# Self-attention with its reciprocal sums applied to the value products, and another order of the work behind it

## The chip, the cores and the metric

The kernel runs on the 8 cores of one Trainium2 chip. Each core computes two of the 16 batches, alone: nothing is exchanged. The metric is the device time of the slowest core, in microseconds (us), and lower is better. The engines are TensorE (PE), VectorE (DVE), ScalarE (ACT), GpSimd (Pool) and SyncE (SP), which issues all transfers. Each works through its own list of instructions in order and waits on semaphores.

## The reference

The program is a small decoder of one attention layer with two attentions, a mixture of experts, a second cross-attention and a second mixture. What the change touches is the first attention (causal self-attention of 56 rows, 16 heads of 32 columns) and what follows it:

```
q, k, v = einsum(xn, wq), einsum(yn, wk), einsum(yn, wv)
a = softmax(einsum('bhsd,bhtd->bhst', q, k) * D ** -0.5)
a = a * mask                       # after the softmax
o = einsum('bhst,bhtd->bhsd', a, v)
x_out = x + o @ li1_w + li1_b
h = gelu(_ln(x_out, ln3_g, ln3_b) @ li2_w + li2_b)
return x_out + h @ li3_w + li3_b
```

The second attention takes its keys and values from a context of 1500 rows with 64 columns, which is layer-normalised first.

## The kernel before

One core holds its 2 x 56 = 112 rows on partitions. The order on every engine is written out by hand in the block at the end of the program. Helpers stand for stages: `sa` is the self-attention, `sa_out` its output projection, `ln3a` the layer norm behind it, `ff1` and `ff1_out` the hidden layer with Gelu, `ln2` and `ln_x2` two layer norms, `xl0` the folded weights and queries of the cross-attention, `xa0` that attention itself.

In `sa`, the scores of all heads lie in two halves of 8 heads, 120 partitions x 448 columns each. VectorE takes the maximum and subtracts it, ScalarE applies the exponential (L380). `dve_normalise` (L416) then sums each half (L421), inverts the sums (L423) and divides the half (L427). `pe_turn` (L343) waits for the divided half and transposes it (L347), `dve_mask` copies it out of PSUM times the causal mask (L439), and `pe_values` (L352) multiplies by the values in 64 small matmuls (L359). `act_values` (L390) copies the two results to `oT` (L394), on which `sa_out` waits. Project's eight matmuls are L241, and its VectorE base addition L224. A layer norm is statistics (L165, L166), variance (L168), a power on Pool (L184) and the normalised tile (L178), which TensorE turns (L190) and ScalarE copies (L199).

The class `Background` holds work for the second attention that is dealt out between these stages: jobs in the order `kkkkyyykkyyyvvvvvv`. A key job (k) is one matmul of 500 columns in two passes (L510) and a ScalarE copy (L537). A context job (y) turns four context tiles (L527 from the context's first batch, L520 from the second, whose tiles are written twice side by side so that one transpose serves both halves). The context's own layer norm runs beside it: VectorE's sum (L577) and mean (L578), Pool's subtraction (`pool_centre`, L583), ScalarE's square (L587), VectorE's variance (L592, L593), Pool's power of 12 columns (L598), and the scaling on VectorE in three parts (`dve_scale`, L607) or on Pool (L613). Pool doubles the second batch (L620).

`xl0.pe_fold` (L931) multiplies the query and key weights of one of four chunks, copied by ScalarE (L946). `xl0.pe_queries` (L978) makes the queries from it, ScalarE and VectorE split them (L993, L1001), and Pool casts the upper half (L1008). Then `xa0.pe_first_max` (L664) and VectorE's maximum over 1500 columns (L830) run for four blocks of the first unit. The attention's steady work starts with L698. `keep_clock` (L112) issues matmuls on constants (L116) where TensorE would wait; nothing reads their results.

## Time and profile before

| | us |
|---|---|
| median of three runs (199.97 to 200.04) | 200.03 |
| the profiled execution | 199.79 |
| its span, slowest core | 198.0 |
| spans of the 8 cores | 197.5 to 198.0 |
| PE busy | 187.2 (95%) |
| ACT busy | 113.1 (57%) |
| DVE busy | 108.6 (55%) |
| POOL busy | 54.8 (28%) |

All times from the trace are counted from the start of the span of core 0. The profiled execution's own time is 1.8 us more than its span. The granted clock of TensorE is 1.00 on all cores (0.999 on one). Busy shares are those of the whole program; the change touches the stretch from about 15 to 43 us.

### The profile page before, as it was taken

The page shows a single profiled execution, that of the slowest core. Times are in us where ns is not written, and L with a number is a line of the kernel's source. Part 1 is how long each engine was busy: PE and PEld are TensorE (multiplying, and loading weights), DVE is VectorE, ACT ScalarE, POOL GpSimd, SP SyncE. Part 2 cuts the span into 40 slices and gives each one's busy share as a digit, 9 for nine tenths or more (in the row PEclk, how much of TensorE's full clock was granted, in tenths as well). Part 3 has the DMA queues.
Part 4 walks back from the last instruction along what each step waited for, and adds up shares of the span by engine and source line. Part 5 has one row for each costly group of instructions (what it writes and reads, how often), then busy time and mean ns, then how long its engine had stood idle before and what let it go on. Part 6 is the DMA issues. An engine that isn't in the chain of part 4 may idle for free.

```text
span 198.0 us, 4174 instructions; the slowest of 8 cores (197.5 to 198.0 us)
## 1 busy us (share of the span) xinstructions
PE 187.2 (95%) x1655; PEld 142.8 (72%) x1655; DVE 108.6 (55%) x241; ACT 113.1 (57%) x278; POOL 54.8 (28%) x58
## 2 busy tenths in 40 slices
PE   8999999989999999999988999989999998989995
PEld 8956667746666645655477999877778786769994
DVE  5269777997576664202062442288988883132421
ACT  2145798247776465764434656423776868843662
POOL 5640655740399980000021300160000010104000
PEclk9999999999999999999999999999999999999999
DMA  6999970000000999949950000599100000000000
GB/s 127 292 253 288 360 157 4 2 0 0 3 2 0 233 195 218 201 87 298 318 236 3 2 0 3 177 311 314 50 0 3 0 3 5 0 3 0 3 0 12
DMA packets 3874, 20.61 MB, mean 104 GB/s; under 512 B 577, under 2 KB 1061, under 8 KB 2831
## 3 DMA queue, kind: packets, MB, share of 16 engines
q1 hardware_dynamic: 3855, 20.35, 37.9%
q8 instruction: 13, 0.21, 0.4%
q14 instruction: 6, 0.05, 0.1%
HBM read 15.68 MB, written 0.06 MB: 79 GB/s over the span
## 4 chain that ended last, share of the span: by engine, by line
PE 75%; DVE 14%; ACT 4%; issue 3%; POOL 3%; DVEq 0%; ACTq 0%; POOLq 0%
PE ps L1050 10%; PE ps L698 8%; PE ps L1338 7%; PE ps L1329 7%; PE ps L116 7%; PE ps L1043 6%; PE ps L1044 5%; PE ps L1252 5%; PE ps L1238 4%; DVE xa_MX L830 2%; DVE xa_MP L841 2%; PE ps L514 2%; PE ps L664 1%; PE ps L241 1%; POOL bg_stat L598 1%
## 5 line engine op out<-in xcount | busy, mean ns | idle before, releaser
L806 ACT ACTIVATE arena<-ps 125x448 f32<-125x448 f32 x96 | 47.8, 543 | 20.9 <-PE ps L1044 13.2
L841 DVE TENSOR_REDUCE xa_MP<-ps 112x1 f32<-112x500 f32 (+1 forms) x66 | 41.2, 673 | 16.3 <-PE ps L698 15.8
L1365 ACT ACTIVATE arena<-ps,consts 128x112 f32<-128x112 f32 x64 | 17.2, 358 | 11.9 <-PE ps L1338 11.9
L184 POOL TENSOR_TENSOR ln_rstd<-ln_var,minus_half 112x1 f32<-112x1 f32 x9 | 5.1, 568 | 59.5 <-DVE ln_var L168 59.5
L116 PE MATMUL ps<-minus_half 128*128 128x128 f32 x132 | 20.4, 306 | 0.9 <-POOL euler L1597 0.9
L1050 PE MATMUL ps<-arena,ytw 125*64 125x448 f32 x96 | 20.7, 552 | 0.0
L116 PEld LDWEIGHTS ps<-minus_half 128*128 128x128 f32 x132 | 19.0, 221 | 1.7 <-POOL euler L1597 0.9
L1043 PE MATMUL ps<-Q,YH 128*125 128x448 f32 x48 | 19.0, 396 | 0.0
L1238 PEld LDWEIGHTS ps<-Q,KS 128*125 128x125 f32 x96 | 15.6, 186 | 4.7 <-issue 1.8
L1238 PE MATMUL ps<-Q,KS 128*125 128x224 f32 x96 | 18.3, 284 | 0.7 <-ACT arena L806 0.4
L1044 PE MATMUL ps<-QM,YLM 128*125 128x448 f32 x48 | 17.5, 366 | 0.0
L1338 PE MATMUL ps<-xnT,W 128*128 128x112 f32 x128 | 16.8, 277 | 0.0
L1329 PE MATMUL ps<-W,arena 128*112 128x128 f32 x128 | 16.3, 273 | 0.0
L1338 PEld LDWEIGHTS ps<-xnT,W 128*128 128x128 f32 x128 | 15.4, 192 | 0.3
L698 PE MATMUL ps<-KS,Q 128*112 128x500 f32 x36 | 14.7, 416 | 0.4 <-ACT V L541 0.4
L1329 PEld LDWEIGHTS ps<-W,arena 128*112 128x112 f32 x128 | 14.8, 177 | 0.0
L1043 PEld LDWEIGHTS ps<-Q,YH 128*125 128x125 f32 x48 | 8.9, 185 | 7.5 <-issue 5.6
L830 DVE TENSOR_REDUCE xa_MX<-ps 128x1 f32<-128x1500 f32 (+1 forms) x8 | 13.3, 1707 | 0.7 <-PE ps L664 0.7
L1418 DVE SCALAR_TENSOR_TENSOR X<-ps,gate,X 112x128 f32<-112x128 f32 x16 | 5.6, 351 | 14.6 <-PE ps L1329 14.3
L1252 PE MATMUL ps<-arena,V 125*32 125x112 f32 x384 | 11.9, 262 | 0.3 <-ACT arena L806 0.3
L1050 PEld LDWEIGHTS ps<-arena,ytw 125*64 125x64 f32 x96 | 5.8, 136 | 8.6 <-issue 5.2
L698 PE MATMUL ps<-YH,Q 128*128 128x500 f32 x30 | 11.8, 403 | 0.0
(176 smaller groups left out, 291.8 us busy)
## 6 DMA issues: line engine op xcount, KB each, us to landing
W<-in_w SPq DMA_DIRECT2D x4, 2048.0 KB
KS<-W SPq DMA_DIRECT2D x12, 375.0 KB, 6.9
arena<-in_a SPq DMA_DIRECT2D x2, 512.0 KB, 10.6
arena<-in_a SPq DMA_DIRECT2D x1, 1024.0 KB, 8.0
arena<-in_a SPq DMA_DIRECT2D x3, 256.0 KB, 8.8
V<-in_fold SPq DMA_DIRECT2D x1, 768.0 KB, 14.1
arena<-in_ctxT SPq DMA_DIRECT2D x1, 750.0 KB, 10.6
arena<-in_ctx SPq DMA_DIRECT2D x1, 672.0 KB
```

What stands on the lines that cost most here:

```text
L116: self.nc.tensor.matmul(self.ps[:, bank, 0:128], some, some, start=True, stop=True, skip_group_check=True)
L698: nc.tensor.matmul(K.ps[0:self.layer.BLOCK, self.MAX_BANKS[n % len(self.MAX_BANKS)], 0:KC], rows, keys, start=True, stop=True).then_inc(se ...
L806: nc.scalar.activation(K.PT[:, st % 2, i, :], K.ps[0:TT, self.SCORE_BANKS[n % len(self.SCORE_BANKS)], 0:UC], ACT.Exp, scale=self.scale).th ...
L830: nc.vector.tensor_reduce(K.xa_MX[rows, b:b + 1], K.ps[rows, bank:bank + NKC, 0:KC], axis=AX.XY, op=ALU.max).then_inc(self.first_max, 1)
L841: nc.vector.tensor_reduce(K.xa_MP[rows, i:i + 1], K.ps[rows, self.MAX_BANKS[n % len(self.MAX_BANKS)], 0:KC], axis=AX.X, op=ALU.max).then_i ...
L1043: nc.tensor.matmul(out, K.YH[:, keys], K.Q[:, cols], start=True, stop=False)
L1044: return nc.tensor.matmul(out, K.YLM[:, keys], K.QM[:, cols], start=False, stop=True)
L1050: last = nc.tensor.matmul(bank[64 * j:64 * j + 64, 0:UC], self.K.ytw[:, NTT * u + t + j, :], pt[:, j, :], start=t == 0, stop=t == NTT - 2, ...
L1238: last = nc.tensor.matmul(out[:, self.GC * g:self.GC * g + self.GC], K.KS[:, 2 * G + g, KEYS * u + TT * t:KEYS * u + TT * t + TT], K.Q[:, ...
L1252: last = nc.tensor.matmul(bank[32 * q:32 * q + 32, 0:cols], self.K.v1[:, VW * (n + q):VW * (n + q) + 32], pt[:, j, cols * q:cols * q + col ...
L1329: last = nc.tensor.matmul(ps[0:T, bank, 0:CH], K.hT[:, e % 2, f, :], self.W2[:, e, f, :], start=f == 0, stop=f == NF - 1)
L1338: last = nc.tensor.matmul(ps[:, self.H_BANKS[e % 2], T * f:T * f + T], self.W1[:, e, 128 * f:128 * f + 128], self.xT, start=True, stop=Tru ...
```

## The change

The exponentials are turned as they are, undivided. VectorE sums both halves and inverts all 16 sums at once. Pool widens the reciprocals from 120x16 to 120x512 (each repeated over its head's 32 columns, in the place of the used keys), TensorE turns them in four transposes into the bank of the first values, and ScalarE copies them out to the place of the used queries. VectorE, in place of ScalarE, copies the value products out and multiplies them by these turned reciprocals.

Behind it the order differs. Two transposes stand right behind the value projection, the key jobs are dealt out one at a time, and the dummy matmuls there go. The third context job of the first batch becomes a job of transposes on doubled tiles, which VectorE writes doubled; Pool copies the single form back later and doubles the second batch as before. On Pool the power of `ln3a` stands ahead of the second subtraction. The fourth fold stands behind the first two score blocks, into another bank, and the Exp table load behind the second query chunk; the Gelu table load stands between two key jobs.

```diff
@@ -284,7 +284,7 @@
     D = 32
-    Q_BANK, K_BANK, V_BANKS, O_BANKS = 7, 0, (4, 5), (2, 3)
+    Q_BANK, K_BANK, V_BANKS, O_BANKS, R_BANK = 7, 0, (4, 5), (2, 3), 4
@@ -295,10 +295,14 @@
         self.sc_done, self.sub_done, self.exp_done = s("sa_scores_done"), s("sa_sub_done"), s("sa_exp_done")
-        self.sum_done, self.normed = s("sa_sum_done"), s("sa_normed")
+        self.sum_done, self.recip_done = s("sa_sum_done"), s("sa_recip_done")
+        self.r_wide, self.r_done, self.r_copied = s("sa_recip_wide"), s("sa_recip_turned"), s("sa_recip_copied")
...
         self.QS, self.KS, self.YS, self.VS, self.E, self.AT = buffers
+        self.RT = self.QS.rearrange("p c t -> p (c t)")[:, 0:480].rearrange("p (c t) -> p c t", c=4)
+        self.RW = self.KS.rearrange("p c u t -> p (c u t)")[0:120, 0:512].rearrange("p (h d) -> p h d", h=HEADS)
@@ -342,12 +346,22 @@
     def pe_turn(self, pe, b):
         nc, ps = self.K.nc, self.K.ps
-        pe.wait_ge(self.normed, b + 1)
+        pe.wait_ge(self.exp_done, b + 1)
...
             last = nc.tensor.transpose(ps[:, 2 + b, 120 * (g % 4):120 * (g % 4) + 120],
                                        self.E[0:120, 2 * g:2 * g + 2, :].rearrange("p h t -> p (h t)"),
                                        self.K.ident[0:120, 0:120])
         last.then_inc(self.tr_done, 1)
+    def pe_recip(self, pe):
+        nc, K = self.K.nc, self.K
+        pe.wait_ge(self.v_copied, 1)
+        pe.wait_ge(self.r_wide, 1)
+        for c in range(4):
+            last = nc.tensor.transpose(K.ps[:, self.R_BANK, 120 * c:120 * c + 120],
+                                       self.RW[:, 4 * c:4 * c + 4, :].rearrange("p h d -> p (h d)"), K.ident[0:120, 0:120])
+        last.then_inc(self.r_done, 1)
@@ -387,12 +401,19 @@
-    def act_values(self, act):
+    def act_recip(self, act):
+        act.wait_ge(self.r_done, 1)
+        self.K.nc.scalar.copy(self.RT, self.K.ps[:, self.R_BANK, 0:480].rearrange("p (c t) -> p c t", c=4)).then_inc(self.r_copied, 1)
+    def dve_values(self, dve):
         nc, ps = self.K.nc, self.K.ps
+        dve.wait_ge(self.r_copied, 1)
         for u in range(NB):
-            act.wait_ge(self.o_done, u + 1)
-            nc.scalar.copy(self.oT[:, :, SQ * u:SQ * u + SQ],
-                           ps[:, self.O_BANKS[u], 0:4 * SQ].rearrange("p (c s) -> p c s", c=4)).then_inc(self.o_copied, 1)
+            dve.wait_ge(self.o_done, u + 1)
+            nc.vector.tensor_tensor(self.oT[:, :, SQ * u:SQ * u + SQ],
+                                    ps[:, self.O_BANKS[u], 0:4 * SQ].rearrange("p (c s) -> p c s", c=4),
+                                    self.RT[:, :, 64 * u:64 * u + SQ], ALU.mult).then_inc(self.o_copied, 1)
@@ -413,23 +434,17 @@
-    def dve_normalise(self, dve, o):
+    def dve_sums(self, dve):
         nc = self.K.nc
-        def total(b):
-            t = self.SM[0:120, 8 * b:8 * b + 8]
+        for b in range(2):
             dve.wait_ge(self.exp_done, b + 1)
-            nc.vector.tensor_reduce(t, self.half(b), axis=AX.X, op=ALU.add).then_inc(self.sum_done, 1)
-            dve.wait_ge(self.sum_done, b + 1)
-            o.then(nc.vector.reciprocal(t, t))
-        def divide(b):
-            e = self.half(b)
-            nc.vector.tensor_tensor(e, e, along(self.SM[0:120, 8 * b:8 * b + 8], SQ), ALU.mult).then_inc(self.normed, 1)
-        total(0)
-        divide(0)
-        total(1)
-        divide(1)
+            nc.vector.tensor_reduce(self.SM[0:120, 8 * b:8 * b + 8], self.half(b), axis=AX.X, op=ALU.add).then_inc(self.sum_done, 1)
+        dve.wait_ge(self.sum_done, 2)
+        nc.vector.reciprocal(self.SM[0:120, :], self.SM[0:120, :]).then_inc(self.recip_done, 1)
+    def pool_recip(self, pool):
+        pool.wait_ge(self.recip_done, 1)
+        self.K.nc.gpsimd.tensor_copy(self.RW, along(self.SM[0:120, :], self.D)).then_inc(self.r_wide, 1)
@@ -514,11 +529,14 @@
                     last = nc.tensor.matmul(ps[0:TT, bank, CH * j:CH * j + CH],
                                             self.ctxT[:, at + TT * j:at + TT * j + TT], self.wv1[u],
                                             start=True, stop=True, skip_group_check=True)
-            elif i >= NKC:
-                pe.wait_ge(self.y_doubled, 1)
+            elif i >= NKC - 1:
+                if i < NKC:
+                    pe.wait_ge(self.y_scaled[0], NKC)
+                else:
+                    pe.wait_ge(self.y_doubled, 2)
                 for j in range(4):
                     last = nc.tensor.transpose(ps[:, bank, TT * j:TT * j + TT],
-                                               self.K.ytd[:, 4 * (i - NKC) + j, :, :].rearrange("p a c -> p (a c)"),
+                                               self.K.ytd[:, 4 * (i - NKC + 1) + j, :, :].rearrange("p a c -> p (a c)"),
@@ -571,10 +589,12 @@
-    def dve_mean(self, dve, o, u):
+    def dve_sum(self, dve, o, u):
+        dve.wait_ge(*self.ctx_loaded)
+        o.then(self.K.nc.vector.tensor_reduce(self.row(0, u), self.batch(self.y, u), axis=AX.X, op=ALU.add))
+    def dve_mean(self, dve, u):
         nc, mean = self.K.nc, self.row(0, u)
-        dve.wait_ge(*self.ctx_loaded)
-        o.then(nc.vector.tensor_reduce(mean, self.batch(self.y, u), axis=AX.X, op=ALU.add))
@@ -603,9 +623,14 @@
     def dve_scale(self, dve, i):
         dve.wait_ge(self.rstd_ready, 1)
-        t = slice(4 * i, 4 * i + 4)
-        self.K.nc.vector.tensor_tensor(self.K.ytw[:, t, :], self.y[:, t, :], along(self.stat[0:TT, 2, t], CTX_C),
-                                       ALU.mult).then_inc(self.y_scaled[0], 1)
+        t, nc = slice(4 * i, 4 * i + 4), self.K.nc
+        if i == NKC - 1:
+            ins = nc.vector.tensor_tensor(self.K.ytd[:, 0:4, :, :], self.y[:, t, :].unsqueeze(2).broadcast_to([TT, 4, 2, CTX_C]),
+                                          self.stat[0:TT, 2, t].unsqueeze(2).unsqueeze(3).broadcast_to([TT, 4, 2, CTX_C]), ALU.mult)
+        else:
+            ins = nc.vector.tensor_tensor(self.K.ytw[:, t, :], self.y[:, t, :], along(self.stat[0:TT, 2, t], CTX_C), ALU.mult)
+        ins.then_inc(self.y_scaled[0], 1)
@@ -616,8 +641,10 @@
     def pool_double(self, pool):
         K = self.K
+        pool.wait_ge(self.y_scaled[0], NKC)
+        K.nc.gpsimd.tensor_copy(K.ytw[:, NTT - 4:NTT, :], K.ytd[:, 0:4, 0, :]).then_inc(self.y_doubled, 1)
         pool.wait_ge(self.y_scaled[1], 1)
-        K.nc.gpsimd.tensor_copy(K.ytd, self.batch(K.ytw, 1).unsqueeze(2).broadcast_to([TT, NTT, 2, CTX_C])
+        K.nc.gpsimd.tensor_copy(K.ytd[:, 4:, :, :], self.batch(K.ytw, 1).unsqueeze(2).broadcast_to([TT, NTT, 2, CTX_C])
@@ -904,7 +931,7 @@
     BLOCKS = [[NB * UC * (w // 2) + 128 * b for b in (range(4, 7) if w % 2 else range(4))] for w in range(UNITS)]
     FEW, MANY = ((1, 1, 0, 1), (1, 0, 1, 1), (1, 1, 0, 1)), ((1, 1, 1, 1), (1, 1, 1, 1), (1, 1, 1, 1))
     MAX_FIRST, MAX_AT = 3, (FEW, MANY, FEW, FEW)
-    Q_BANKS, VB_BANK, O_BANKS, M_BANKS = (6, 7), 5, (0, 1), (5, 3, 2, 5)
+    Q_BANKS, VB_BANK, O_BANKS, M_BANKS = (6, 7), 5, (0, 1), (5, 3, 2, 7)
@@ -926,8 +953,6 @@
             pe.wait_ge(self.w_loaded[c // 2], 16)
-            if c == 3:
-                pe.wait_ge(self.m_copied, 1)
@@ -1474,7 +1499,7 @@
     W1, W2, b2 = sb("W1", [128, NE * HID]), sb("W2", [128, NE * NF * CH]), sb("b2", [NE, CH])
-    K.ytd = W1[0:TT, 0:2 * NTT * CTX_C].rearrange("p (t a c) -> p t a c", a=2, c=CTX_C)
+    K.ytd = W1[0:TT, 0:2 * (NTT + 4) * CTX_C].rearrange("p (t a c) -> p t a c", a=2, c=CTX_C)
@@ -1522,7 +1547,7 @@
                       oT[:, :, :], m_done, [(ylm_filled, 1), (qm_cleared, 1)], (bg.high_done, n_y), (bg.low_done, bg.lows[n_y]),
-                      [(bg.mm_done, bg.after("y", NKC)), (bg.y_doubled, 1)])
+                      [(bg.y_doubled, 2), (bg.y_doubled, 2)])
@@ -1604,9 +1629,10 @@
             nc.gpsimd.memset(K.QM[0:64, :].bitcast(F32), 0.0).then_inc(qm_cleared, 1)
+            sa.pool_recip(pool)
             bg.pool_centre(pool, 0)
+            ln3a.pool(pool)
             bg.pool_centre(pool, 1)
-            ln3a.pool(pool)
             bg.pool_rstd(pool, 0)
@@ -1616,9 +1642,9 @@
             xl0.pool_queries(pool, range(2, 4))
+            bg.pool_double(pool)
+            pool.wait_ge(bg.y_doubled, 2)
             xl0.pool_ones(pool, 0)
-            bg.pool_double(pool)
-            pool.wait_ge(bg.y_doubled, 1)
             xl0.pool_ones(pool, 1)
@@ -1649,26 +1675,26 @@
             sa.pe_scores(pe)
-            bg.pe(pe, 2)
             sa.pe_turn(pe, 0)
-            K.keep_clock(7, 2)
             sa.pe_turn(pe, 1)
-            K.keep_clock(7, 3)
+            bg.pe(pe, 1)
+            sa.pe_recip(pe)
             sa.pe_values(pe)
-            K.keep_clock(7, 1)
+            bg.pe(pe, 1)
             sa_out.pe_base(pe)
             sa_out.pe(pe)
-            xl0.pe_fold(pe, range(2))
+            xl0.pe_fold(pe, range(1))
             bg.pe(pe, 1)
             ln3a.pe(pe)
-            bg.pe(pe, 1)
+            xl0.pe_fold(pe, range(1, 2))
             ff1.pe(pe)
...
             ff1_out.pe(pe)
+            bg.pe(pe, 1)
             xl0.pe_fold(pe, range(2, 3))
-            bg.pe(pe, NKC)
+            bg.pe(pe, NKC - 1)
             ln_x2.pe(pe)
-            xl0.pe_fold(pe, range(3, 4))
+            bg.pe(pe, 1)
             xl0.pe_queries(pe, 0)
@@ -1677,6 +1703,8 @@
+            pe.wait_ge(xl0.ql_done, 2 * NB)
+            xl0.pe_fold(pe, range(3, 4))
             xl0.pe_queries(pe, 2)
@@ -1754,24 +1782,26 @@
             sa.act_exp(act)
-            bg.act(act, 2)
-            sa.act_values(act)
+            sa.act_recip(act)
+            bg.act(act, 1)
+            load_table(ACT.Gelu)
+            bg.act(act, 1)
             bg.act_square(act, 0)
-            load_table(ACT.Gelu)
+            xl0.act_fold(act, range(1))
+            bg.act(act, 1)
+            ln3a.act(act)
             bg.act_square(act, 1)
-            xl0.act_fold(act, range(1))
-            ln3a.act(act)
             xl0.act_fold(act, range(1, 2))
             ff1.act(act)
-            bg.act(act, 2)
-            load_table(ACT.Exp)
+            bg.act(act, 1)
             xl0.act_fold(act, range(2, 3))
...
             bg.act(act, 1)
-            xl0.act_fold(act, range(3, 4))
             xl0.act_queries(act, 0)
             xl0.act_queries(act, 1)
+            load_table(ACT.Exp)
+            xl0.act_fold(act, range(3, 4))
             xl0.act_queries(act, 2)
@@ -1804,12 +1834,15 @@
             sa.dve_scores(dve, o)
-            sa.dve_normalise(dve, o)
+            sa.dve_sums(dve)
             sa.dve_mask(dve)
-            bg.dve_mean(dve, o, 0)
             dve.wait_ge(row_loaded, 16)
             sa_out.dve_base(o)
-            bg.dve_mean(dve, o, 1)
+            bg.dve_sum(dve, o, 0)
+            sa.dve_values(dve)
+            bg.dve_mean(dve, 0)
+            bg.dve_sum(dve, o, 1)
+            bg.dve_mean(dve, 1)
             ln3a.dve(dve, o, lambda: sa_out.dve_copy(o))
```

## Rows read from the trace of the kernel before

**Rows 1.** The page, part 4: the chain that ended last, its share by engine.
```profile
PE 75%; DVE 14%; ACT 4%; issue 3%; POOL 3%; DVEq 0%; ACTq 0%; POOLq 0%
```
**Rows 2.** Timeline, 14.9 to 22.2 us: start us, us, engine, line, operation, idle before.
```profile
14.96 0.61 DVE L421 TENSOR_REDUCE sa_SM<-arena 120x8 f32<-120x448 f32 x1
15.08 0.58 ACT L380 ACTIVATE arena<-arena 120x448 f32<-120x448 f32 x1 [0.61 <-DVE arena L414]
15.60 0.20 DVE L423 RECIPROCAL sa_SM<-sa_SM 120x8 f32<-120x8 f32 x1
...
16.70 0.58 PE L347 MATMUL ps<-consts,arena 120*128 120x120 f32 x4
...
18.61 0.66 DVE L439 TENSOR_TENSOR arena<-ps,consts 128x480 f32<-128x480 f32 x1 [0.16 <-PE ps L347]
...
19.41 0.99 PE L359 MATMUL ps<-arena 56*32 56x56 f32 x64 [0.16 <-DVE arena L439]
20.07 0.74 ACT L394 COPY oT<-ps 128x224 f32<-128x224 f32 x2 [2.31 <-PE ps L359]
...
20.42 3.05 POOL L583 TENSOR_TENSOR arena<-arena,bg_stat 125x768 f32<-125x768 f32 x2 [8.39 <-DVE bg_stat L578]
...
21.42 0.49 DVE L578 TENSOR_SCALAR bg_stat<-bg_stat 125x12 f32<-125x12 f32 x1
...
22.09 0.30 DVE L165 BATCH_NORM_STATS2 ln_stats<-ps 112x6 f32<-112x128 f32 x1 [0.17 <-PE ps L241]
```
**Rows 3.** The chain that ended last, 28 to 46 us: start us, us, what.
```profile
32.49 0.87 PE ps L931 x2
33.36 1.79 PE ps L978 x16
...
36.48 3.25 DVE xa_MX L830 x2
...
41.72 1.94 PE ps L510 x4
```
**Rows 4.** Busy us of each engine in one stretch, granted clock, DMA share, GB/s.
```profile
13.00:35.00 22.00, 21.21 (x202) 14.34 (x198) 17.82 (x44) 15.72 (x31) 9.43 (x8) 1.00 0.73 202
```
**Rows 5.** Groups of 14 to 45 us: count, busy us, mean ns, idle before.
```profile
L598 POOL TENSOR_TENSOR bg_stat<-bg_stat,minus_half 125x12 f32<-125x12 f32 x2 | 4.6, 2277 | 1.7 <-DVE bg_stat L593 1.7
...
L1008 POOL CAST QM<-Q 64x224 fp32r<-64x224 f32 x8 | 2.8, 372 | 3.1 <-ACT Q L993 3.0
...
L946 ACT COPY W<-ps 128x512 f32<-128x512 f32 x4 | 2.3, 574 | 0.0
...
L577 DVE TENSOR_REDUCE bg_stat<-arena 125x12 f32<-125x768 f32 x2 | 1.9, 942 | 0.0
...
L587 ACT ACTIVATE ytw<-arena 125x768 f32<-125x768 f32 x2 | 1.7, 835 | 1.1 <-POOL arena L583 1.1
...
L620 POOL COPY W<-ytw 125x1536 f32<-125x1536 f32 x1 | 1.5, 1462 | 0.1
...
L578 DVE TENSOR_SCALAR bg_stat<-bg_stat 125x12 f32<-125x12 f32 x2 | 0.7, 332 | 0.1
```
**Rows 6.** Timeline, 24 to 27 us.
```profile
24.09 0.41 DVE L178 TENSOR_SCALAR XA<-ps,ln_mv,ln_rstd 112x128 f32<-112x128 f32 x1 [1.09 <-POOL ln_rstd L184]
...
25.79 0.29 DVE L224 TENSOR_TENSOR base<-base,XO 112x128 f32<-112x128 f32 x1
...
26.68 1.09 ACT L279 ACTIVATE oT<-ps,consts 128x112 f32<-128x112 f32 x4 [0.38 <-PE ps L266]
```
**Rows 7.** Timeline, 30 to 32 us.
```profile
30.70 0.42 DVE L607 TENSOR_TENSOR ytw<-arena,bg_stat 125x256 f32<-125x256 f32 x1
...
31.56 0.35 DVE L178 TENSOR_SCALAR XA<-X,ln_mv,ln_rstd 112x128 f32<-112x128 f32 x1 [0.44 <-POOL ln_rstd L184]
```
**Rows 8.** Line 184, 20 to 35 us: shortest, median, longest ns; first, last start.
```profile
L184 POOL TENSOR_TENSOR ln_rstd<-ln_var,minus_half x3: 546/554/661, 23.4 to 30.9; 112x1 f32<-112x1 f32 x3
```
**Rows 9.** Transfers issued at 6.15 to 6.7 us: size, us to landing.
```profile
V<-in_fold SPq DMA_DIRECT2D x1, 768.0 KB, 14.1
```

## The prediction, made before the changed kernel was run

> **What bounds the kernel now.** I read the page's share of the chain of work that ended last first: TensorE 75% of the span, VectorE 14% [rows 1]. The change lies between 15 and 45 us, and there the timeline and the chain have to be read in order of time. Up to 22 us it is the softmax of self-attention: the second exponential ends at 15.66, VectorE sums, inverts, divides, TensorE turns, VectorE masks until 19.27, and only then the value products start at 19.41 [rows 2]. From 22 to 36 us it is a relay between all engines. From 36.5 it is VectorE's four large maxima, from 41.7 TensorE alone [rows 3]. What is gained before 41.7 and not lost again should reach the end, since what follows is TensorE's own row of work, whose order the change leaves alone. The granted clock is 1.00 from 13 to 35 us [rows 4].
>
> **Part 1, the softmax.** Removed from the path: one reciprocal (0.20), two divisions of the size of a sum (0.61 each), and TensorE's wait for them. VectorE's second sum now starts at the exponential's end, 15.73 to 16.34; one reciprocal ends at 16.57. TensorE turns the first half behind the value projection and the second at about 15.9 to 16.5, so both masks follow at once: two of 0.65 that overlap slightly, ending near 17.8, against 19.27 [rows 2].
>
> Added on the path: Pool widens 120x16 to 120x512. No row shows this form. Pool's copy of 1536 columns takes 1.46 us and its cast of 224 takes 0.37 [rows 5]; a line through both gives 0.61 for 512, which I take, as the operation is a plain copy. The lower bound is the 0.37, the upper the 2.28 of Pool's power of 12 columns [rows 5]. So it runs 16.66 to 17.27; four turns (0.58, matmuls start about 0.24 after the release, as 15.66 + 0.24 above) end near 18.1. The value products start at 18.0 to 18.1 instead of 19.41, so Pool's copy, not the mask, is what is late, by 0.2.
>
> ScalarE copies the turned sums (480 columns; its 512-column copy takes 0.57 [rows 5]) by 18.7. VectorE has a base addition (0.29 [rows 6]) and a context sum (0.94 [rows 5]) queued ahead of its multiplications, both of which end at about 19.0. The two multiplications replace ScalarE's two copies of 0.74 together [rows 2]; VectorE takes 0.65 for 480 columns, so some 0.37 for 224, pipelined 0.7. They end at 19.7 against 20.81. The output projection's statistics started 1.28 after that end [rows 2]. Between values and projection TensorE now has one background key job (4 matmuls for two jobs are 1.94, so 0.97 each [rows 3]), which makes it late by 0.2. The statistics could start at 21.15, against 22.09.
>
> **Part 2, the centring.** The first mean is ready at 19.7, so Pool subtracts (1.47) until 21.25. VectorE's second mean division falls inside. In the trace this very operation, started at 21.42 inside the first subtraction (20.42 to 21.89), took 0.49 and ended with it [rows 2]; both together took 0.66, so the one outside took 0.17 [rows 5]. I take that stall again, longer: from 20.7 to 21.27. The statistics start at 21.3, a gain of 0.8. The Trainium skill, SBUF — State Buffer, Who interferes with whom, states an exclusive lock of the port pair that VectorE and Pool share; by that rule, the trace agrees for this pair.
>
> Then the order pays: the variance's power on Pool (0.55 [rows 8]) no longer waits for the second subtraction. The normalised tile, 24.09 before [rows 6], starts at 22.7. But the second subtraction now runs 22.65 to 24.12, the square behind it (0.84 [rows 5]) to 25.0 on ScalarE, then a fold copy (0.57), and only then the four Gelus: 25.5 against 26.68 [rows 6]. The gain is 1.2 there, though the tile itself gained 1.4. The Gelu table load, between two key copies, sits where ScalarE has 2.1 us (19.2 to 21.3) until the first subtraction is there; what of it exceeded that, less the second key copy, would delay the squares and so the Gelus one for one.
>
> **Part 3, to the queries.** Base, first variance and first scaling on VectorE are done when the hidden projection ends (about 27.15), since Pool's power of twelve columns (2.28) runs 24.4 to 26.7. The last scaling now writes 512 columns: 256 take 0.42 [rows 7], 448 took 0.61 in the sums, so 0.69 by both. In the trace Pool's last power, begun at 30.9, lay partly under such a scaling (30.70 to 31.12 [rows 7]): it took 0.66 where the median is 0.55 [rows 8], and ended 0.40 after the scaling. With all 1.2 sooner but 0.27 longer, the tile starts at 30.7 against 31.56 [rows 7]: the gain falls to 0.87. Behind it the path improves: the third turned context job no longer stands ahead of the tile's turn, and the fold (0.87 in the chain) not ahead of the queries [rows 3]; ScalarE's second context copy (0.65) is now the one just before. The queries start at about 32.15 against 33.36, a gain of 1.2.
>
> **Part 4, the maxima.** The maxima start at 35.3 against 36.48. The moved fold (0.9 to 1.0) stands between the first two score blocks and the third query chunk. TensorE finishes those blocks at 36.0, the fold at 36.95, the chunk at 37.95; ScalarE's copies end at 38.6, when VectorE finishes its second maximum (38.55). So the fold just fits, and trims the gain to about 1.05. ScalarE's Exp load lies at 34.7 to 36.2, before the fold is there. TensorE's two key jobs start at 40.65 against 41.72 [rows 3]. Pool's doubling is ready at 42.6 and is asked for at 46; its copies need no path time.
>
> **Queues and transfers.** SP starts the second weights 1.4 us sooner, behind all others. The first fold weights are issued at 6.2 and land 14.1 later, at 20.3 [rows 9]; they are asked for at 21.1. A later landing by 0.5 is absorbed by ScalarE's queue before the Gelus.
>
> **Sum.** 1.4 at the values, minus 0.6 (copy behind the context sum, the key job, the stall) is 0.8 at the statistics, plus 0.4 by the order on Pool is 1.2, minus 0.35 by the wide scaling, plus 0.35 by the moved jobs is 1.2, minus 0.15 by the fold is 1.05. The profiled execution took 199.79 with a span of 198.0; it would take 198.74 with 196.95. It stands 0.24 under the median of 200.03, so I forecast 199.0.
>
> **Rivals.** (a) The relay gives back more: one or two of the exact fits (fold against maximum, wide scaling against power, second subtraction against Gelus) miss by 0.3 each. Gain 0.1 to 0.7, 199.3 to 199.9. For: three steps fit within 0.2. (b) More gain: the stall does not return and the scaling is cheaper; 1.2 to 1.7, 198.3 to 198.8. (c) Slower: Pool's widening costs like its slowest small operation, 2.28 instead of 0.61. It stands ahead of the values in TensorE's queue, so 1.67 is lost one for one, and 1.05 - 1.67 gives 200.65; it turns to slower from a copy of 1.66 on. Against: Pool's copies go by columns. (d) Pool's power holds VectorE's two-input additions. By place: the base addition at about 24.5 would wait until 26.7, the second variance and the scaling behind it, and the layer's statistics would start at about 28.6, not 27.15; that takes 1.4, so about 200.4. The trace speaks against it: the addition at 25.79 kept its 0.29 [rows 6] although a power of 2.28 [rows 5] had begun on Pool. The Trainium skill, SBUF — State Buffer, Who interferes with whom, has it as a rule that a VectorE instruction with two SBUF inputs waits for a Pool instruction that reads SBUF and began first; here the row disagrees. (e) The change's twelve removed dummy matmuls let the clock fall. TensorE is busy 21.2 of the 22 us from 13 to 35 at full clock now [rows 4], and I find no new gap over 0.5 us; at the lower level, 1.2 GHz, each us of its work would take a second one, so 1 to 3 us slower. (f) Nothing arrives: within 0.1 of now.
>
> **Chances.** Forecast (gain 0.7 to 1.2) 0.55; (a) 0.22; (b) 0.08; (c) 0.04; (d) 0.03; (e) 0.03; (f) 0.05. A measurement tells 0.2%, 0.4 us, from no change. Faster by more: 0.55, 0.08 and most of (a), 0.18, make 0.81. Same: 0.04 of (a) and (f) make 0.09. Slower: 0.10. The range from 198.4 to 199.9 leaves out (c), (d), (e) and the edges of (b) and (f).
>
> **What would show it.** Value products at 18.0 to 18.1 behind Pool's copy of about 0.6; the second mean at 0.6 instead of 0.17; Pool's power directly behind the variance; Gelus at 25.5; the power under the wide scaling; the first large maximum at 35.3; the two key jobs at 40.65; from there every line 1.05 earlier. It is wrong if the widening takes over 1 us, if the fold delays the third maximum, or if the stage behind 41.7 does not move with its start.

## The result, and the profile after

The changed kernel took 198.99 us (median of five runs, 198.78 to 199.56) against 200.03. The ratio is 0.9957, its 95% interval 0.9947 to 0.9968. The ratios, here and below, leave out an execution that took over 1.5% longer than the fastest of its kernel with a lower granted clock on some core; the medians are of all executions. The profiled execution has a span of 196.9 us on its slowest core, core 6, against 198.0. The forecast was 199.0, with 196.95 for the span. The number came out; several of the steps behind it did not.

The page's chain by engine, answering to [rows 1], has an entry that was not there:

```profile
PE 74%; DVE 8%; DMA 7%; ACT 4%; SPq 3%; issue 2%; POOL 0%; DVEq 0%
```

The next fence is the changed kernel's timeline on core 0, the core on which [rows 2] and [rows 7] were read (start us, us, engine, line, operation, idle before).

```profile
15.13 0.58 ACT L394 ACTIVATE arena<-arena 120x448 f32<-120x448 f32 x1 [0.61 <-DVE arena L435]
...
16.71 0.62 POOL L447 COPY arena<-sa_SM 120x512 f32<-120x512 f32 x1 [5.21 <-DVE sa_SM L443]
...
17.48 0.60 PE L362 MATMUL ps<-consts,arena 120*128 120x120 f32 x4 [0.24 <-POOL arena L447]
...
18.01 0.99 PE L373 MATMUL ps<-arena 56*32 56x56 f32 x64
...
18.82 0.69 DVE L414 TENSOR_TENSOR oT<-ps,arena 128x224 f32<-128x224 f32 x2
...
19.67 1.48 POOL L603 TENSOR_TENSOR arena<-arena,bg_stat 125x768 f32<-125x768 f32 x1 [2.34 <-DVE bg_stat L598]
...
20.48 0.69 DVE L598 TENSOR_SCALAR bg_stat<-bg_stat 125x12 f32<-125x12 f32 x1
...
21.17 0.30 DVE L165 BATCH_NORM_STATS2 ln_stats<-ps 112x6 f32<-112x128 f32 x1
...
21.95 0.56 POOL L184 TENSOR_TENSOR ln_rstd<-ln_var,minus_half 112x1 f32<-112x1 f32 x1 [0.81 <-DVE ln_var L168]
...
23.98 0.84 ACT L607 ACTIVATE ytw<-arena 125x768 f32<-125x768 f32 x1
...
24.17 2.29 POOL L618 TENSOR_TENSOR bg_stat<-bg_stat,minus_half 125x12 f32<-125x12 f32 x1 [0.22 <-DVE bg_stat L613]
24.32 0.29 DVE L224 TENSOR_TENSOR base<-base,XO 112x128 f32<-112x128 f32 x1
...
24.73 0.57 ACT L971 COPY W<-ps 128x512 f32<-128x512 f32 x1
25.20 1.09 ACT L279 ACTIVATE oT<-ps,consts 128x112 f32<-128x112 f32 x4
...
29.22 0.68 DVE L629 TENSOR_TENSOR W<-arena,bg_stat 125x512 f32<-125x512 f32 x1
29.39 0.93 POOL L184 TENSOR_TENSOR ln_rstd<-ln_var,minus_half 112x1 f32<-112x1 f32 x1 [1.20 <-DVE ln_var L168]
...
30.35 0.35 DVE L178 TENSOR_SCALAR XA<-X,ln_mv,ln_rstd 112x128 f32<-112x128 f32 x1 [0.44 <-POOL ln_rstd L184]
...
31.11 0.44 ACT L199 ACTIVATE xnT<-ps,consts 128x112 f32<-128x112 f32 x1
...
31.60 2.04 PE L1003 MATMUL ps<-xnT,W 128*128 128x112 f32 x16
...
34.91 3.33 DVE L857 TENSOR_REDUCE xa_MX<-ps 128x1 f32<-128x1500 f32 x2
...
40.22 1.94 PE L525 MATMUL ps<-arena 128*128 128x500 f32 x4 [0.52 <-DVE xa_MX L857]
...
43.18 0.94 PE L725 MATMUL ps<-YH,Q 128*128 128x500 f32 x3
```

The value products start 2.88 behind the second exponential (18.01 - 15.13), where it was 4.33 (19.41 - 15.08 in [rows 2]). Pool's widening takes 0.62. The second mean takes 0.69 and ends with the subtraction. Pool's power under the wide scaling takes 0.93. Up to there the profile reads like the forecast. But the first large maximum is at 34.91, not 35.3, and the key jobs at 40.22, not 40.65.

To compare cores and runs I use one stretch from here on: from the start of the second exponential to the first matmul of the steady attention (L698 before, L725 after). Four lines of the kernel before, core 0, give its end, the maxima and two points on the way, Pool's power and the queries:

```profile
23.42 0.55 POOL L184 TENSOR_TENSOR ln_rstd<-ln_var,minus_half 112x1 f32<-112x1 f32 x1
...
33.20 1.93 PE L978 MATMUL ps<-xnT,W 128*128 128x112 f32 x16
...
36.41 3.33 DVE L830 TENSOR_REDUCE xa_MX<-ps 128x1 f32<-128x1500 f32 x2
...
44.68 0.95 PE L698 MATMUL ps<-YH,Q 128*128 128x500 f32 x3
```

That stretch is 44.68 - 15.08 = 29.60 before, and 43.18 - 15.13 = 28.05 after, 1.55 less. What follows it takes 153.3 (198.0 - 44.68; 196.5 - 43.18), on every core of both profiles. So the gain of the computation is 1.55, not 1.05. Core 6, the slowest, shows where the rest is:

```profile
14.67 0.58 ACT L394 ACTIVATE arena<-arena 120x448 f32<-120x448 f32 x1 [0.61 <-DVE arena L435]
...
17.52 0.29 DVE L224 TENSOR_TENSOR base<-X,rows 112x128 f32<-112x128 f32 x1 [0.26 <-DMA rows<-in_rows]
...
21.46 1.13 PE L956 MATMUL ps<-V 128*128 128x512 f32 x2 [0.80 <-DMA V<-in_fold]
...
43.56 0.95 PE L725 MATMUL ps<-YH,Q 128*128 128x500 f32 x3
```

It had the second exponential 0.46 ahead of core 0 and is 0.38 behind it at the end, 28.89 for the stretch. TensorE stood 0.80 for the first fold weights. Core by core:

| profile | core | second exponential | waits for transfers | stretch | span |
|---|---|---|---|---|---|
| before | 0 | 15.08 | none | 29.60 | 198.0 |
| before | 5 | 14.84 | fold 0.54 | 29.77 | 197.9 |
| after | 0 | 15.13 | none | 28.05 | 196.5 |
| after | 4 | 15.21 | none | 28.03 | 196.6 |
| after | 1 | 15.15 | fold 0.21 | 28.29 | 196.7 |
| after | 5 | 14.97 | fold 0.30 | 28.39 | 196.7 |
| after | 6 | 14.67 | row 0.26, fold 0.80 | 28.89 | 196.9 |

The first row of the table stands for seven cores of the kernel before (29.59 to 29.62), and the third for five of the changed one (28.03 to 28.05). Before, one wait of 0.54 cost 0.17; after, waits of 0.21 and 0.30 cost 0.24 and 0.34, no less than themselves.

### The profile page after: what moved, and what is told of

Read it like the earlier page. It is cut to its first block, busy times and chain, and to the rows that moved or that the text cites. A ratio compares the mean times of both kernels' runs of the same rounds, so it can differ in the third digit from the quotient of the medians.

```text
span 196.9 us, 4136 instructions; the slowest of 8 cores (195.7 to 196.9 us)
## 1 busy us (share of the span) xinstructions
PE 185.3 (94%) x1635; PEld 140.7 (71%) x1635; DVE 108.2 (55%) x240; ACT 113.7 (58%) x277; POOL 56.0 (28%) x60
## 4 chain that ended last, share of the span: by engine, by line
PE 74%; DVE 8%; DMA 7%; ACT 4%; SPq 3%; issue 2%; POOL 0%; DVEq 0%
PE ps L1075 10%; PE ps L725 8%; PE ps L1363 7%; DMA V<-in_fold 7%; PE ps L1354 7%; PE ps L1068 6%; PE ps L1069 5%; PE ps L1277 5%; PE ps L1263 4%; PE ps L116 3%; DVE xa_MX L857 2%; DVE xa_MP L868 2%; PE ps L529 2%; PE ps L241 2%; PE ps L525 2%
## 5 line engine op out<-in xcount | busy, mean ns | idle before, releaser
L116 PE MATMUL ps<-minus_half 128*128 128x128 f32 x120 | 18.0, 302 | 0.9 <-POOL euler L1622 0.9
L116 PEld LDWEIGHTS ps<-minus_half 128*128 128x128 f32 x120 | 16.9, 218 | 1.6 <-POOL euler L1622 0.9
L725 PE MATMUL ps<-KS,Q 128*112 128x500 f32 x36 | 14.6, 416 | 0.4 <-ACT V L559 0.4
L725 PE MATMUL ps<-YH,Q 128*128 128x500 f32 x30 | 11.8, 403 | 0.0
## 6 DMA issues: line engine op xcount, KB each, us to landing
V<-in_fold SPq DMA_DIRECT2D x1, 768.0 KB, 14.7
```

What stands on the lines that cost most here:

```text
L116: self.nc.tensor.matmul(self.ps[:, bank, 0:128], some, some, start=True, stop=True, skip_group_check=True)
L725: nc.tensor.matmul(K.ps[0:self.layer.BLOCK, self.MAX_BANKS[n % len(self.MAX_BANKS)], 0:KC], rows, keys, start=True, stop=True).then_inc(se ...
```

## The experiments

Two questions were open: whether the late transfers are what separates 1.05 from 1.55, and which terms of the sum were real. The theory is that the computation gained 1.55 and that the one queue of transfers, which did not get faster, now ends some waits. The rival is that the cores differ by their first inputs only, and that the profile's waits are absorbed.

**The changed kernel again.**

> The changed kernel as it is, beside the three edits that follow. Both theories: 199.0, about 1.0 under the kernel before. Theory A (late fold weights): the wait for the first fold weights shows on some cores (up to 0.8 us) and not on others, and the spans of cores with it are the longest, 0.2 to 0.4 over those without. Theory B (late first inputs): the second exponential's start, and not the fold's wait, orders the cores' spans.

198.74, ratio 0.9946 (0.9932 to 0.9961). It serves as the comparison for the next three. Of the seven cores at a granted clock of 1.00, cores 1, 2 and 3 waited 0.46, 0.57 and 0.29 for the fold weights and had stretches of 28.70, 28.67 and 28.38, against 28.02 to 28.05 on the other four. So the wait is not absorbed. The spans follow both theories: the two longest, 196.7 and 196.6, are cores 2 and 1, which waited; the next, 196.5, is core 7 with the latest second exponential of the seven (15.15); and the shortest, 196.0, is core 3, which waited but had its exponential at 14.33.

Core 4 shows more than its waits. VectorE waited 1.57 for the first row there, TensorE 1.07 behind it, and then 1.21 for the fold weights (TensorE's timeline):

```profile
21.32 1.10 PE L241 MATMUL ps<-arena,oT 128*112 128x128 f32 x8 [1.07 <-DVE oT L414]
23.62 1.87 PE L956 MATMUL ps<-V 128*128 128x512 f32 x2 [1.21 <-DMA V<-in_fold]
25.29 1.87 PE L525 MATMUL ps<-arena 128*128 128x500 f32 x2
```

TensorE had been busy 1.25 of the 2 us from 19 to 21 and 1.10 of the 2 us from 21 to 23. Its granted clock was 0.50 from 24 to 27 us, the lower level of 1.2 GHz, so the key job took 1.87 instead of 1.00. The stretch was 32.16 (47.29 - 15.13), the span 200.6 and the execution 202.5. Core 4's mean granted clock over the span was 0.991. In the 61 executions of the kernel before that stand beside the experiments, no single core shows such a fall. It stands right behind the waits; that they brought it about is not shown by a run of its own.

**A key job ahead of the first fold.**

```diff
+            bg.pe(pe, 1)
             xl0.pe_fold(pe, range(1))
-            bg.pe(pe, 1)
...
+            bg.act(act, 1)
             xl0.act_fold(act, range(1))
-            bg.act(act, 1)
```

> One background key job stands ahead of the first fold on TensorE, and its copy ahead of the fold's on ScalarE, so that the fold weights are asked for 0.93 us later with nothing idle. Theory A: no core waits for the fold weights any more; from the second exponential to the steady attention every core takes about 28.05 us, as core 0 of the changed kernel did, where core 6 took 28.9; the slowest core gains 0.2 to 0.4, 198.6 to 198.8. Theory B: nothing changes, 199.0, as the wait is absorbed by ScalarE's queue ahead of the Gelus.

198.91, ratio 0.9949 (0.9935 to 0.9963): no gain over the changed kernel. The fold's wait was gone on all eight cores, and seven had a stretch of 28.03 to 28.05. Core 7 had another wait, TensorE's timeline:

```profile
25.27 1.15 PE L266 MATMUL ps<-xnT,arena 128*128 128x112 f32 x8 [1.04 <-DMA arena<-in_a]
```

These are the weights of the hidden layer, next but one in the same queue. Its stretch was 28.88 and its span, 197.3, the longest. So the wait was real, without it seven cores had 28.05, and yet the slowest core did not get faster: theory A had the mechanism and missed the time. The fold's transfer was only the first of several that are late together.

**The first fold weights in two transfers.**

```diff
-            sp.dma_start(fold[:, 0:3 * 512], d["fold"][:, 0:3 * 512]).then_inc(fold_loaded, 16)
+            sp.dma_start(fold[:, 0:2 * 512], d["fold"][:, 0:2 * 512]).then_inc(fold_loaded, 16)
+            sp.dma_start(fold[:, 2 * 512:3 * 512], d["fold"][:, 2 * 512:3 * 512]).then_inc(fold_mid_loaded, 16)
...
```

> The first fold transfer is split in 512 KB, all that the first fold reads, and 256 KB behind it. Theory A: the first part lands some 0.8 us sooner (256 KB at about 300 GB/s) and the wait goes or shrinks to 0.1; 198.6 to 198.8. Theory B: 199.0.

198.84, ratio 0.9943 (0.9931 to 0.9955), not to be told from 0.9946. No core waited for the fold, but three waited for the hidden layer's weights, the longest on core 1 (TensorE's timeline), which with a row wait of 0.57 had a stretch of 29.42:

```profile
25.06 1.15 PE L266 MATMUL ps<-xnT,arena 128*128 128x112 f32 x8 [1.01 <-DMA arena<-in_a]
```

**The second mean behind the variance.**

```diff
-            bg.dve_mean(dve, 1)
-            ln3a.dve(dve, o, lambda: sa_out.dve_copy(o))
+            ln3a.dve(dve, o, lambda: (sa_out.dve_copy(o), bg.dve_mean(dve, 1)))
```

> VectorE's second mean division moves behind the variance of the layer norm, where Pool's first subtraction is over. It should take 0.17 instead of 0.69. Theory of the stall as I priced it in the prediction: the statistics start 0.3 sooner on every core, 198.7. Rival, from the changed kernel's trace: on most cores TensorE's projection ends just when the stall ends, so the statistics start at most 0.1 sooner there, and only a core whose base addition waited for its row gains 0.3; time 198.9 to 199.0.

199.18, ratio 0.9962 (0.9947 to 0.9977), one core waiting for transfers with 29.20. VectorE on core 0:

```profile
20.87 0.30 DVE L165 BATCH_NORM_STATS2 ln_stats<-ps 112x6 f32<-112x128 f32 x1 [0.79 <-PE ps L241]
...
21.81 0.17 DVE L598 TENSOR_SCALAR bg_stat<-bg_stat 125x12 f32<-125x12 f32 x1
```

The mean took 0.17 again, but the statistics, freed of it, waited 0.79 for TensorE's projection. They started 6.10 behind the second exponential, against 6.04 (21.17 - 15.13) with the stall, and the stretch was 28.10. The stall that I priced at 0.15 lay wholly under the projection. Removing it cost 0.06 instead, as the rival had it. That is the stretch of cores without a wait; the medians lie 0.44 apart (199.18 and 198.74), which their intervals do not tell from each other.

**The widening twice.**

```diff
         self.K.nc.gpsimd.tensor_copy(self.RW, along(self.SM[0:120, :], self.D)).then_inc(self.r_wide, 1)
+        pool.wait_ge(self.r_wide, 1)
+        self.K.nc.gpsimd.tensor_copy(self.RW, along(self.SM[0:120, :], self.D)).then_inc(self.r_wide, 1)
...
-        pe.wait_ge(self.r_wide, 1)
+        pe.wait_ge(self.r_wide, 2)
```

> Pool widens the reciprocals twice, one copy behind the other, 0.61 more. Numbers are from the second exponential's start to the first score block of the steady attention, on a core that waits for no transfer: 29.60 before the change, 28.04 behind it. Theory A (the widening stands alone on the path, as the prediction has it): value products start 0.65 later and the stretch takes 28.7, time 199.4. Theory B (VectorE's context sum ahead of the multiplications covers part): under 28.4.

199.39, ratio 0.9982 (0.9958 to 1.0006). The interval reaches over 1 because three of the ten executions took 200.1 to 201.3, each with one core far behind the others at full clock; none of these was traced. On the five cores without a wait the stretch was 28.70 to 28.72, 0.67 more, with the products 3.55 behind the exponential instead of 2.88. Pool's copy is on the path one for one. The timeline of core 0 shows one thing more:

```profile
16.62 0.61 POOL L447 COPY arena<-sa_SM 120x512 f32<-120x512 f32 x1 [4.45 <-DVE sa_SM L443]
17.30 0.61 POOL L449 COPY arena<-sa_SM 120x512 f32<-120x512 f32 x1
17.55 0.51 DVE L224 TENSOR_TENSOR base<-X,rows 112x128 f32<-112x128 f32 x1
...
18.59 0.99 PE L373 MATMUL ps<-arena 56*32 56x56 f32 x64
```

The base addition takes 0.51 where it takes 0.28 alone, and is over 0.15 behind the end of Pool's second copy.

**Each part alone.** The first has the kernel before with the new softmax.

```diff
             sa.pe_scores(pe)
-            bg.pe(pe, 2)
             sa.pe_turn(pe, 0)
-            K.keep_clock(7, 2)
             sa.pe_turn(pe, 1)
-            K.keep_clock(7, 3)
+            bg.pe(pe, 1)
+            sa.pe_recip(pe)
             sa.pe_values(pe)
-            K.keep_clock(7, 1)
+            bg.pe(pe, 1)
...
+            sa.pool_recip(pool)
             bg.pool_centre(pool, 0)
             bg.pool_centre(pool, 1)
             ln3a.pool(pool)
```

> The kernel before with the new softmax alone: undivided turns, widened reciprocals, multiplied value products; Pool's order, the folds, the context jobs and the table loads as before. Theory A (both parts gain on their own, as in the prediction's sum): statistics about 0.9 sooner as in the changed kernel, but Pool's power waits for the second subtraction; the stretch takes 28.9 to 29.0, time 199.3 to 199.5. Theory B (without the new order Pool and ScalarE take the gain back): 29.4 to 29.6, time 199.9.

199.36, ratio 0.9969 (0.9953 to 0.9985). Five cores of eight had 28.78 to 28.81, 0.80 under the kernel before; two waited for the fold weights, and core 1 had 28.93 without such a wait. Pool on core 0:

```profile
19.54 3.05 POOL L600 TENSOR_TENSOR arena<-arena,bg_stat 125x768 f32<-125x768 f32 x2 [2.34 <-DVE bg_stat L595]
22.55 0.56 POOL L184 TENSOR_TENSOR ln_rstd<-ln_var,minus_half 112x1 f32<-112x1 f32 x1
```

The second has the new order with the old softmax.

```diff
             sa.pe_scores(pe)
+            bg.pe(pe, 2)
             sa.pe_turn(pe, 0)
+            K.keep_clock(7, 2)
             sa.pe_turn(pe, 1)
-            bg.pe(pe, 1)
-            sa.pe_recip(pe)
+            K.keep_clock(7, 3)
             sa.pe_values(pe)
-            bg.pe(pe, 1)
+            K.keep_clock(7, 1)
...
-            sa.dve_sums(dve)
+            sa.dve_normalise(dve, o)
```

> The changed kernel with the softmax of before: the divided weights are turned, ScalarE copies the value products, the dummy matmuls stand between; all the rest in the new order. Theory A: about 0.55 from Pool's power ahead of the second subtraction and the moved fold; the stretch takes 29.0, time 199.3 to 199.5; with e4 it adds up to the whole 1.56 within 0.2. Theory B (the new order only serves the new softmax): 29.5 or more.

199.66, ratio 0.9987 (0.9977 to 0.9998). All eight cores had 29.01 to 29.03, 0.58 under the kernel before, and none waited for a transfer. Pool on core 0:

```profile
20.36 1.47 POOL L588 TENSOR_TENSOR arena<-arena,bg_stat 125x768 f32<-125x768 f32 x1 [8.21 <-DVE bg_stat L583]
22.81 0.56 POOL L184 TENSOR_TENSOR ln_rstd<-ln_var,minus_half 112x1 f32<-112x1 f32 x1 [0.98 <-DVE ln_var L168]
```

0.80 and 0.58 make 1.38; together they gave 1.55. The difference is in Pool's power. Behind the start of the statistics it began 1.33 later in the kernel before (22.09 in [rows 2], 23.42), 1.51 with the new softmax alone (the statistics were at 15.01 + 6.03 = 21.04, the power at 22.55), and 0.78 with the new order (21.95 - 21.17; the same with the old softmax). So the order is worth 0.55 alone and 0.73 with the new softmax. 0.80 + 0.73 is 1.53.

**The third context job in its old form, in the new place.**

```diff
-            elif i >= NKC - 1:
...
+            elif i >= NKC:
...
-        if i == NKC - 1:
...
```

> The changed kernel with the third context job in its old form: the scaling writes 256 columns (0.42, not 0.68) and TensorE turns it in eight matmuls (1.07, not 0.59), in the new place. Pool's power should take 0.66 instead of 0.93. Theory A (the prediction: the longer scaling and the power under it are on the path): the stretch falls by 0.2 or more less what TensorE's longer job costs, so 27.8 to 27.95. Theory B (ScalarE's copy of the second context job, which ends at 31.1, stands just before the tile's copy and hides the power): the tile's copy starts when it did, and the longer job ends 0.1 behind the time at which the queries started: 28.1 to 28.2.

199.31, ratio 0.9956 (0.9939 to 0.9974). The six cores without a wait had 28.17 to 28.18, 0.13 more. Core 0:

```profile
29.41 0.66 POOL L184 TENSOR_TENSOR ln_rstd<-ln_var,minus_half 112x1 f32<-112x1 f32 x1 [1.20 <-DVE ln_var L168]
...
30.45 0.68 ACT L558 ACTIVATE YH<-ps,consts 128x500 fp32r<-128x500 f32 x1 [0.18 <-PE ps L542]
...
30.75 1.07 PE L542 MATMUL ps<-consts,ytw 125*64 125x125 f32 x16
31.02 0.44 ACT L199 ACTIVATE xnT<-ps,consts 128x112 f32<-128x112 f32 x1
...
31.76 2.04 PE L993 MATMUL ps<-xnT,W 128*128 128x112 f32 x16
```

The power takes 0.66 instead of 0.93, as said. But ScalarE is still at its copy of the second context job (30.45 to 31.13) when the turned tile is there, so the tile's copy starts at 31.02. Behind the exponential (15.16 on this core) that is 15.86, against 15.98 (31.11 - 15.13) in the changed kernel: 0.12 sooner, not 0.27. The job's longer form (1.07) then ends where the queries could have begun. Theory B: the doubled tiles cost Pool 0.27, of which ScalarE's queue covers more than half, and TensorE's shorter turn (0.59) more than repays the rest.

**The fourth fold ahead of the queries again.**

```diff
+            xl0.pe_fold(pe, range(3, 4))
             xl0.pe_queries(pe, 0)
             xl0.pe_queries(pe, 1)
...
-            pe.wait_ge(xl0.ql_done, 2 * NB)
-            xl0.pe_fold(pe, range(3, 4))
             xl0.pe_queries(pe, 2)
...
+            xl0.act_fold(act, range(3, 4))
             xl0.act_queries(act, 0)
...
-            xl0.act_fold(act, range(3, 4))
```

> The changed kernel with the fourth fold ahead of the queries again, on TensorE and ScalarE. Theory A: it delays the queries by its own 0.85, and nothing behind gives that back: 28.9 for the stretch, and the time from the first large maximum to the steady attention stays 8.27. Theory B (the prediction: at its new place the fold trims the gain by 0.15, since the chunk behind it just misses the maximum): that time falls by 0.15 where the fold is gone from there, to 8.1.

One timed execution, 199.63. Four cores without a wait had 28.52 to 28.54, 0.49 more. TensorE, and the first maximum, on core 6:

```profile
30.57 0.59 PE L538 MATMUL ps<-consts,W 125*128 125x125 f32 x4
...
31.00 1.03 PE L958 MATMUL ps<-V 128*128 128x512 f32 x2
...
31.86 1.94 PE L1005 MATMUL ps<-xnT,W 128*128 128x112 f32 x16
...
35.07 3.33 DVE L857 TENSOR_REDUCE xa_MX<-ps 128x1 f32<-128x1500 f32 x2
...
43.34 0.95 PE L725 MATMUL ps<-YH,Q 128*128 128x500 f32 x3
```

The time from the first maximum to the steady attention stayed 8.27 (43.34 - 35.07), as before the change (44.68 - 36.41) and after it (43.18 - 34.91). So the moved fold trims nothing at its new place. At the old one it costs 0.49 and not 0.85. It begins 16.20 behind the second exponential (14.80 on this core), and the queries 17.06, where the changed kernel starts them at 16.47 (31.60 - 15.13). So 0.27 of the fold lies in TensorE's wait for the tile's copy, 0.59 reaches the queries and 0.49 the first maximum. Both theories had one size wrong.

**All transfers in the order of need.**

```diff
+            sp.dma_start(rows[:, 0:1, :], d["rows"][:, 0:1, :]).then_inc(row_loaded, 16)
             sp.dma_start(wkv1, d["wkv1"]).then_inc(ctxT_loaded, 16)
...
-            sp.dma_start(rows[:, 1:, :], d["rows"][:, 1:, :]).then_inc(rows_loaded, 16)
+            sp.dma_start(rows[:, 1:4, :], d["rows"][:, 1:4, :]).then_inc(rows_loaded, 16)
             sp.dma_start(a1[:, 4 * 512:], d["a1"][:, 4 * 512:]).then_inc(a1b_loaded, 16)
             sp.dma_start(fold[:, 3 * 512:], d["fold"][:, 3 * 512:]).then_inc(fold_rest_loaded, 16)
+            sp.dma_start(rows[:, 4:, :], d["rows"][:, 4:, :]).then_inc(late_rows_loaded, 16)
...
```

> The changed kernel with its transfers in the order in which they are asked for: the first row ahead of the context, the first fold weights split in 512 and 256 KB, and of the 392 KB of rows only the three that are read early (168 KB) ahead of the hidden layer's weights. Theory A (what is left of the spread over cores is late transfers of the one queue): no core waits for a transfer behind the second exponential, each takes 28.05 from there to the steady attention, time 198.3 to 198.6, the fastest of all and with less spread. Theory B (the queue as a whole is late, so another transfer is waited for, as the hidden layer's weights were when the fold's wait was removed): 198.8 to 199.1.

199.06, ratio 0.9957 (0.994 to 0.9975); the changed kernel beside it took 199.12. Six cores had 28.03 to 28.04; no core waited for fold or hidden weights. But two waited for the context, core 0 by 1.01 on VectorE:

```profile
18.53 0.95 DVE L594 TENSOR_REDUCE bg_stat<-arena 125x12 f32<-125x768 f32 x1 [1.01 <-DMA arena<-in_ctx]
```

Theory B: with the row ahead, the context is what is late. The edit neither won nor lost; no version was found that beats the changed kernel.

**A transfer that nobody needs ahead of the fold weights.**

```diff
+            sp.dma_start(wq1, d["wq1"]).then_inc(l1_loaded, 16)
             sp.dma_start(fold[:, 0:3 * 512], d["fold"][:, 0:3 * 512]).then_inc(fold_loaded, 16)
...
-            sp.dma_start(wq1, d["wq1"]).then_inc(l1_loaded, 16)
```

> The changed kernel with one transfer of 256 KB that nobody needs early moved ahead of the first fold weights. Theory A: they and all behind them land about 0.9 later, most cores now wait for the fold weights or the hidden layer's, and the stretch grows by 0.5 to 0.9 on those; time 199.3 to 199.8. Theory B (the slack is larger than that, and the waits seen are rare disturbances): stretch 28.05 on most cores, 199.0.

199.8, ratio 1.0013 (0.9986 to 1.004): not to be told from the kernel before, with the computation unchanged. The figure has two parts. Seven of the ten executions took 199.27 to 199.99, median 199.60, where the changed kernel beside them took 199.12 and the kernel before 199.95; so in these the late transfer takes more than half of the gain. The other three took 201.24 to 201.94, each with one core at a mean granted clock of 0.991, the figure of core 4 above; they were not traced. In the profiled execution, one of the seven, six of eight cores waited for the fold weights, 0.45 to 1.62, and had stretches of 28.63 to 29.71. TensorE on core 1, the longest wait:

```profile
21.99 1.12 PE L956 MATMUL ps<-V 128*128 128x512 f32 x2 [1.62 <-DMA V<-in_fold]
```

**The changed kernel a third time.**

> The changed kernel as it is, for the comparison with the transfers in another order: 198.8 to 199.1, some cores waiting for the fold weights or the hidden layer's.

199.12, ratio 0.9961 (0.9939 to 0.9982). Four of eight cores waited for transfers; the slowest, core 3, twice (TensorE's timeline), with a stretch of 30.07 and a span of 198.2, while cores 0, 4, 6 and 7 had 28.03 to 28.04 and 196.1 to 196.5:

```profile
21.97 1.12 PE L956 MATMUL ps<-V 128*128 128x512 f32 x2 [1.12 <-DMA V<-in_fold]
...
26.21 1.15 PE L266 MATMUL ps<-xnT,arena 128*128 128x112 f32 x8 [1.31 <-DMA arena<-in_a]
```

## Why the prediction was right in its number and wrong in parts

Times below are counted from the second exponential, on cores that wait for no transfer.

- **The value products** were forecast 1.4 sooner, behind Pool's copy of 0.61. They came 1.45 sooner behind a copy of 0.62, and doubling the copy cost 0.67. This step held, and with it the case against the rival of a copy of 2.28.
- **The statistics** were forecast 0.8 sooner and came 0.97 sooner (7.01 to 6.04). The term that failed is the stall of the second mean. It happened, at 0.69, but lay under TensorE's projection, and taking it away gained nothing. I had let it end the projection's wait from sums of 1.28 and 0.2; the projection was what ended last.
- **The Gelus** were forecast 1.2 sooner, with 0.4 of that from Pool's order. They came 1.53 sooner (26.68 - 15.08 = 11.60, against 25.20 - 15.13 = 10.07). Of the 0.33 that was missing, 0.17 is the statistics'. The rest is ScalarE's queue, where I added whole durations (0.84 for the square, 0.57 for the fold copy) behind the subtraction's end: from the square's start to the Gelus' it took 1.22 (23.98 to 25.20), since neighbours overlap. So Pool's order gave 0.56 there where 0.4 was priced; the two partial kernels put it at 0.55 alone and 0.73 with the new softmax.
- **The wide scaling** was given -0.35 and its measured step, the second normalised tile, is -0.27 (16.48 to 15.22 is 1.26). The scaling took 0.68 for 0.69, and the power under it behaved as said, at 0.93. That the path would be 0.27 shorter without it did not hold: the narrow form was 0.13 slower.
- **The moved jobs** were given +0.35 and gave +0.39 (queries 1.65 sooner, 33.20 - 15.08 against 31.60 - 15.13). The fold's own share at that point is 0.59, so the other moves took 0.20 back.
- **The fold between score blocks and queries** was given -0.15. It was 0: from the first maximum nothing changed. The 0.10 that was lost lies ahead of it, between the queries' start and the first maximum: the 16 query matmuls take 2.04 right behind the turned job, and 1.93 or 1.94 right behind a fold.
- **Transfers.** The step that failed outright: the fold weights land at 20.3, are asked for at 21.1, and half a microsecond later would be absorbed. I read the landing on one core of one execution; on core 5 of the same execution they landed at 22.3, and TensorE waited 0.54 for them. On the slowest core they were 0.80 late and cost 0.84 of its stretch. That ScalarE's queue ahead of the Gelus would take it up was wrong, since the key job, the tile's turn and the second fold stand behind the first fold on TensorE.

So the forecast of 1.05 was a computation gain under-priced by 0.5, and a loss to transfers that it lacked. That the two cancel is luck. In the profiled execution the slowest core gained 1.12: 1.55, less 0.84 for its waits, plus 0.41 because its second exponential stood at 14.67 where the slowest core before had it at 15.08. Without the waits core 4 would have been last with 196.6, so they cost that execution 0.3. The shortest execution of the changed kernel, 198.42 with spans of 196.0 to 196.5, stands 1.5 under the 199.95 of the kernel before beside it, which is what the stretch without waits gives.

Of the rivals, (b), more gain, is what cores without a wait showed, though the stall did return, at no cost, and the scaling was as long as said. (a), the relay gives back more, is what the stretch of the slowest core showed, 0.71, through a mechanism that (a) did not name. (c) is excluded by the copy of 0.62. (d) is excluded by the row at 24.32: the addition began inside the power of 24.17 and took 0.29. Of (e) nothing was seen in the first profile, with a granted clock of 1.00 on all cores; but core 4 of its repetition fell to 0.50 behind waits for transfers, which (e) did not name either. Whether the removed dummy matmuls have a part in that was not tested.

Shown by runs are the terms of the stall, the widening, both parts, the scaling and the fold, and that 256 KB ahead in the queue takes more than half of the gain, with the three slowest executions all of it. That the queue as a whole is late on some cores rests on three edits which each removed one wait and met the next. Why a core is the late one in one execution and not in the next stays open; the traces show only that core 6 moved 262 GB/s from 18 to 23 us where core 0 moved 310, with its transfer engines busy all that time in both.

## What to carry to other kernels

When a relay gets shorter, check the landing time of every transfer that it asks for, on all cores, against the new time of asking: the least slack over the cores decides, not one core's. A kernel timed by its slowest core gains what its unlucky core gains. And price a stall by what would end the wait without it: three of the costs in this sum (stall, wide scaling, fold) were real durations that lay under something else.

## What the runs showed of the hardware

- Pool and VectorE held each other up in some pairs only. VectorE's small division (0.17) begun in Pool's subtraction took 0.69 and ended with it. Its two-input addition (0.28) begun in Pool's copy of 512 columns took 0.51. The same kind of addition begun inside Pool's power of 2.28 took 0.29, before and after the change (25.79 inside 25.64 to 27.92; 24.32 inside 24.17 to 26.46). The other way round, Pool's power (0.55) begun under a scaling took 0.66 or 0.93 and ended about 0.4 behind the scaling's end. The Trainium skill, SBUF — State Buffer, Who interferes with whom, gives the rule for VectorE instructions with two SBUF inputs beside Pool's reads. The copy agrees with it, and so does the power that begins under a scaling, but the addition inside the power of 2.28 does not.
- The schedule between transfers repeats closely over cores and executions (28.02 to 28.05 for the changed kernel on every core that waited for none), while the first fold weights, issued at 6.24 on core 2 and 6.69 on core 6 of the changed kernel, landed 12.8 and 14.7 later, at 19.0 and 21.4. So a change of 0.06 shows in the stretch between two instructions of a core without waits, where the timed executions of the same kernel spread over 0.78 and more.
- The granted clock fell to 0.50 for 3 us on one core whose TensorE had just waited 1.07 and 1.21, and its matmuls of 500 columns took 1.87 for two instead of 1.00. With 256 KB ahead in the queue, core 1 waited 1.62 for the same weights, was busy 1.37 and 1.01 of the same two stretches (19 to 21 and 21 to 23 us) where this core was busy 1.25 and 1.10, and kept 1.00; what tells the two apart stays open.
